# Early-fusion kernel: VectorE's scan and its product with C, each done in two instructions (two blocks, then one)

## The chip, the cores and the metric

The kernel runs on one core of one Trainium2 chip. The metric is the device time of one execution in microseconds, from several runs of the same program. One more execution is taken with the hardware profiler on; its trace gives all rows below. Engines are named as in the profile: PE is TensorE (PEld its weight loads), DVE is VectorE, ACT is ScalarE, POOL is GpSimd, SP is SyncE, which issues most DMAs.

## The reference, cut to what matters

32 images are cut into patches and embedded (L = 274 positions of width 192 with the text). A normalised copy goes through a selective-scan layer with 384 inner channels, 16 states and two directions, then through a router with 8 experts. The change touches the selective scan only:

```python
def step(h, inp):
    d_t, u_t, b_t, c_t = inp
    dA = jnp.exp(d_t[..., None] * A)
    h = h * dA + (d_t * u_t)[..., None] * b_t[:, None, :]
    y_t = jnp.einsum('bdn,bn->bd', h, c_t)
    return (h, y_t)
...
y_scanned = y_dirs[0] + jnp.flip(y_dirs[1], axis=1)
y_gated = y_scanned * z
```

For each channel and each state n, h follows a recurrence over the 274 positions; y is the sum over n of h times C, and the second direction runs from the last position to the first.

## The kernel before

**Units.** The 384 channels lie as J = 3 blocks of 128 partitions, one behind the other in the free dimension. One unit is one state n of one direction k: u = 16 k + n, so a batch (one image) has UN = 32 units. In a unit all three blocks are treated together. Each block has LP = 275 columns, a zero column ahead of its 274 positions. A scan over 825 columns therefore starts anew at each block: the zero column of both inputs makes the state zero there. In the direction k = 1 the same columns are read backwards.

**Who does what in a unit.** ScalarE computes dA = exp(delta * A) into the PSUM tile da_ps (L776, three instructions of 274 columns, one per block), which has two slots, u % 2. GpSimd computes du * B into dbu_s (L546, two units in one instruction), eight slots, four units ahead. VectorE scans (L1115): `state = da * state + dbu`. Ten units of a batch are GpSimd's (n = 1, 4, 7, 10, 13 of each direction): there the scan's output replaces dbu_s, and GpSimd multiplies it by C into hp (L558). In the other 22 units (VectorE's) the output replaces da_ps, and VectorE itself multiplies the 3 x 274 columns by C into hc (L1126), a ring of four slots. TensorE adds hc (L958) and hp (L953) into the PSUM tile y_ps with a product by the identity, in two halves of columns.

**Order.** Each engine has its queue written out by hand, `body(i, p, g)` for batch i, a loop over the 32 units. All waiting is on counting semaphores. On VectorE a unit is `scan(i, u)` and, in VectorE's units, `times_c(i, u, p)`. The scan waits for dbu_ok (GpSimd) and da_ok (ScalarE) and raises scan_ok. The product waits for hc_free (TensorE, four units of VectorE back) and for scan_ok, its own engine's last scan, and raises hc_full. ScalarE's `exps` for unit u waits for hc_full of unit u - 2 where that is one of VectorE's, else for its scan_ok, since both share a slot of da_ps. GpSimd's `times_b` waits for scan_ok of the units that held its slots, and its `times_c` for scan_ok of its unit. At u = 0 VectorE does the gate of the batch before (L1103), yg = y_ps * z, behind unit 0's product. It waits for TensorE's last sums of that batch.

**Beside the units** TensorE, ScalarE and GpSimd prepare the next batches and finish the last one, at units given by tables (`USES`, `SG_AT`, `SOFT_AT`, `LN_AT`): patch embedding (L884), input projection with the convolution (L899, taken by ScalarE in L637), the projections for dt, B and C (L924, L928), z (L915), the output projection (L934, L937, taken in L640), the sigmoid (L753 to L762), softplus (L743, L746), two layer norms. GpSimd also does delta (L516), du (L521) and u (L529). SyncE loads the rows of B and C, broadcast to 128 partitions, once per direction and batch.

Behind the 32 batches comes the expert part: routing on VectorE, then 76 tiles of 128 rows, gathered and scattered by indirect DMA.

Of the kernel before, what the change touches and what calls it, by code (L numbers as in the profile page):

```python
# [5 lines left out]
def early_fusion_kernel(nc: bass.Bass, patches, txt, convT, conv_bias, cls, pos, inT, dw_rows, dw_b, xpT, dtT, dt_b,  # L6
                        a_logs, d_skip, outT, router_w, router_b, w_head, w_rest, w3, out):
    f32, bf16, u32, i32 = mybir.dt.float32, mybir.dt.bfloat16, mybir.dt.uint32, mybir.dt.int32
    ALU, ACT, AX = mybir.AluOpType, mybir.ActivationFunctionType, mybir.AxisListType
# [7 lines left out]
    L = NPOS + NTXT  # L17
    J = outT.shape[1]
# [23 lines left out]
    with top:  # L42
        def sem(name):
            return top.enter_context(nc.semaphore(name))
# [60 lines left out]
        LP = L + 1  # L105
        POOL_N = [n for n in range(NS - 2) if n % 3 == 1]
        NP = len(POOL_N)
        ND = NS - NP
        RING = 4
        RINGP = 2  # L110
        HALVES = [(0, 512), (512, J * L)]
        SLOTS = 8
        AHEAD = 4
# [9 lines left out]
        hc = sb(s2, "hc", [128, RING, J * L])  # L123
        hp = sb(s2, "hp", [128, RINGP, J * L])
        yg = sb(s2, "yg", [128, J, L])
        rows_bc = [sb(s2, f"rows_bc{k}", [128, 2, NS, L]) for k in range(2)]
        b_all = [rows_bc[k][:, 0, :, :] for k in range(2)]
        c_all = [rows_bc[k][:, 1, :, :] for k in range(2)]
        dbu_s = sb(s2, "dbu_s", [128, SLOTS, J, LP])
        ps2 = ExitStack()  # L130
        da_ps = ps(ps2, "da_ps", [128, 2, 1024])
# [89 lines left out]
        dbu_ok = sem("dbu_ok")  # L221
        da_ok = sem("da_ok")
        scan_ok = sem("scan_ok")
        hc_full = sem("hc_full")
        hc_free = sem("hc_free")
        hp_full = sem("hp_full")
# [102 lines left out]
        def is_first(i):  # L329
            return isinstance(i, int) and i == 0  # L330
# [7 lines left out]
        def on_pool(u):  # L338
            return u % NS in POOL_N
# [4 lines left out]
        def dve_units(i, u):  # L344

            return 2 * ND * i + sum(1 for v in range(u) if not on_pool(v))
# [135 lines left out]
        def _(gp):  # L482
# [67 lines left out]
            def times_c(i, u):  # L550
# [4 lines left out]
                m = pool_units(0, u)  # L555
                if not (is_first(i) and m < RINGP):
                    gp.wait_ge(hp_free, pool_units(i, u) - RINGP + 1)
                gp.tensor_tensor(hp[:, m % RINGP, :].rearrange("p (j t) -> p j t", j=J), dbu_s[:, u % SLOTS, :, 1:LP],  # L558
                                 c_all[k][:, n:n + 1, :].to_broadcast([128, J, L]), ALU.mult).then_inc(hp_full, 1)
# [310 lines left out]
        def _(pe):  # L870
# [76 lines left out]
            def add(i, u, p):  # L947

                last = u == LATE[-1]
                if on_pool(u):  # L950
                    pe.wait_ge(hp_full, pool_units(i, u) + 1)
                    for a, b in HALVES:
                        mm = pe.matmul(y_ps[:, a:b], ident[:, :], hp[:, pool_units(0, u) % RINGP, a:b], start=False, stop=last)  # L953
                    mm.then_inc(hp_free, 1)
# [116 lines left out]
        def _(dve):  # L1071
# [33 lines left out]
            def scan(i, u):  # L1105

                k = u // NS
                dve.wait_ge(dbu_ok, UN * i + u + 1)
                dve.wait_ge(da_ok, UN * i + u + 1)
                a = da_ps[:, u % 2, 0:J * LP]  # L1110
                b = dbu_s[:, u % SLOTS, :, :].rearrange("p j t -> p (j t)")
                o = b if on_pool(u) else a
                if k == 1:
                    a, b, o = a[:, ::-1], b[:, ::-1], o[:, ::-1]
                dve.tensor_tensor_scan(o, a, b, 0.0, ALU.mult, ALU.add).then_inc(scan_ok, 1)  # L1115

            def times_c(i, u, p):
                k, n = u // NS, u % NS
                if n == 0:
                    dve.wait_ge(c_in[k], 16 * i + 16)  # L1120
                m = dve_units(0, u)
                if not (is_first(i) and m < RING):
                    dve.wait_ge(hc_free, dve_units(i, u) - RING + 1)
                dve.wait_ge(scan_ok, UN * i + u + 1)
                h = da_ps[:, u % 2, 0:J * LP].rearrange("p (j t) -> p j t", j=J)[:, :, 1:LP]
                dve.tensor_tensor(hc[:, (m + 2 * ND * p) % RING, :].rearrange("p (j t) -> p j t", j=J), h, c_all[k][:, n:n + 1, :].to_broadcast([128, J, L]), ALU.mult)\  # L1126
                   .then_inc(hc_full, 1)

            def body(i, p, g):
# [170 lines left out]
```

## Time and profile before

| what | value |
|---|---|
| median of 3 runs | 3203.05 us (3202.97 to 3203.28) |
| the profiled execution's own time | 3203.33 us |
| its span, first to last instruction | 3201.5 us |
| mean granted TensorE clock (share of 2.4 GHz) | 0.975 |
| instructions | 43945 |

The page has the busy time of each engine as a share of the span, then the span in 40 slices of about 80 us with the busy share in tenths. Further down it groups the instructions by line; a group's last part is the time for which its engine was idle just before them, and what ended it. The timeline lists each instruction with its start and its length in us; where an instruction's start lies before the end of the one above it on the same engine, the two overlap in the record.

### The profile page before, as it was taken

The page shows a single profiled execution, that of the slowest core. Times are in us where ns is not written, and L with a number is a line of the kernel's source. Part 1 is how long each engine was busy: PE and PEld are TensorE (multiplying, and loading weights), DVE is VectorE, ACT ScalarE, POOL GpSimd, SP SyncE. Part 2 cuts the span into 40 slices and gives each one's busy share as a digit, 9 for nine tenths or more (in the row PEclk, how much of TensorE's full clock was granted, in tenths as well). Part 3 has the DMA queues.
Part 4 walks back from the last instruction along what each step waited for, and adds up shares of the span by engine and source line. Part 5 has one row for each costly group of instructions (what it writes and reads, how often), then busy time and mean ns, then how long its engine had stood idle before and what let it go on. Part 6 is the DMA issues. An engine that isn't in the chain of part 4 may idle for free. (4 is left out here: it accounts for less than half of the span.)

```text
span 3201.5 us, 43945 instructions
## 1 busy us (share of the span) xinstructions
PE 2897.8 (91%) x11164; PEld 1807.1 (56%) x11164; DVE 2754.8 (86%) x2074; ACT 2299.8 (72%) x5804; POOL 2760.7 (86%) x1184
## 2 busy tenths in 40 slices
PE   6899999999999999999999999999999987389998
PEld 4455555555555555555555555555555553256665
DVE  1999999999999999999999999999999999732322
ACT  4778877877777777787777777777888875334433
POOL 3999999999999999999999999999999998434343
PEclk7999999999999999999999999999999999689999
DMA  5233333333333333333333333333333332312221
GB/s 176 105 128 133 133 126 122 122 132 133 133 127 117 119 121 123 132 133 131 124 133 133 133 133 131 131 124 121 123 129 133 125 122 89 77 53 62 63 60 49
DMA packets 72409, 375.30 MB, mean 117 GB/s; under 512 B 17738, under 2 KB 42884, under 8 KB 55492
## 3 DMA queue, kind: packets, MB, share of 16 engines
q1 hardware_dynamic: 63748, 351.30, 31.5%
q0 software_dynamic: 8512, 22.46, 2.4%
q8 instruction: 39, 0.64, 0.1%
q14 instruction: 110, 0.90, 0.1%
HBM read 343.01 MB, written 30.71 MB: 117 GB/s over the span
## 5 line engine op out<-in xcount | busy, mean ns | idle before, releaser
L546 POOL TENSOR_TENSOR dbu_s<-rows_bc,du 128x1644 f32<-128x1644 f32 x512 | 1728.6, 3387 | 36.2 <-POOL hp L558 23.0
L776 ACT ACTIVATE da_ps<-delta,a_neg 128x274 f32<-128x274 f32 x3072 | 1343.5, 479 | 446.6 <-DVE hc L1126 369.8
L1115 DVE TENSOR_TENSOR_SCAN da_ps<-da_ps,dbu_s 128x825 f32<-128x825 f32 x704 | 1314.1, 1867 | 47.6 <-ACT da_ps L776 47.6
L958 PE MATMUL y_ps<-hc,ident 128*128 128x512 f32 (+1 forms) x2816 | 1134.7, 527 | 120.1 <-DVE hc L1126 119.6
L958 PEld LDWEIGHTS y_ps<-hc,ident 128*128 128x128 f32 x2816 | 511.1, 192 | 602.4 <-issue 378.2
L1126 DVE TENSOR_TENSOR hc<-da_ps,rows_bc 128x822 f32<-128x822 f32 x704 | 714.7, 1015 | 75.0 <-DVE da_ps L1115 2.8
L558 POOL TENSOR_TENSOR hp<-dbu_s,rows_bc 128x822 f32<-128x822 f32 x320 | 569.2, 1779 | 56.3 <-DVE dbu_s L1115 56.0
L1115 DVE TENSOR_TENSOR_SCAN dbu_s<-da_ps,dbu_s 128x825 f32<-128x825 f32 x320 | 597.4, 1867 | 0.0
L953 PE MATMUL y_ps<-hp,ident 128*128 128x512 f32 (+1 forms) x1280 | 494.1, 508 | 0.0
L953 PEld LDWEIGHTS y_ps<-hp,ident 128*128 128x128 f32 x1280 | 243.1, 190 | 199.2 <-issue 153.6
L899 PE MATMUL misc<-hx,inT 96*128 96x274 f32 x1152 | 286.3, 399 | 2.1 <-DVE diag_d L1095 1.5
L606 POOL DMA_INDIRECT out<-o_s,idx_u x76 | 75.0, 987 | 211.8 <-DVE o_s L1230 207.5
L899 PEld LDWEIGHTS misc<-hx,inT 96*128 96x128 f32 x1152 | 221.8, 193 | 56.9 <-issue 1.8
L1221 DVE TENSOR_TENSOR act_s<-g,up_ps 128x512 f32<-128x512 f32 x76 | 52.3, 688 | 206.9 <-ACT g L857 206.9
L857 ACT ACTIVATE g<-up_ps 128x512 f32<-128x512 f32 x76 | 45.4, 598 | 208.4 <-PE up_ps L1045 208.4
L928 PE MATMUL misc<-dt_in,dtT_s 48*128 48x274 f32 x384 | 139.5, 447 | 13.8 <-ACT dt_in L659 9.4
L884 PE MATMUL misc<-convT_s,xt 128*99 128x192 f32 (+1 forms) x768 | 138.8, 332 | 8.6 <-DVE posb L1081 8.6
L1039 PE MATMUL up_ps<-rows_bc,xsT 128*128 x304 | 144.7, 599 | 0.3 <-issue 0.3
L915 PE MATMUL misc<-hx,inT_z 96*128 96x274 f32 x384 | 105.5, 411 | 37.1 <-ACT x2T L643 22.1
L884 PEld LDWEIGHTS misc<-convT_s,xt 128*99 128x99 f32 (+1 forms) x768 | 127.6, 169 | 19.9 <-DMA emb_bias<-in_conv_bias 8.6
L516 POOL TENSOR_TENSOR delta<-relx,absx 128x822 f32<-128x822 f32 x64 | 123.8, 1934 | 10.7 <-ACT absx L746 10.7
L521 POOL TENSOR_TENSOR du<-delta,u_s 128x822 f32<-128x822 f32 x64 | 115.5, 1804 | 6.9 <-POOL delta L516 2.9
(154 smaller groups left out, 2926.7 us busy)
## 6 DMA issues: line engine op xcount, KB each, us to landing
rows_bc<-bc_rows SPq DMA_DIRECT2D x128, 2192.0 KB, 8.9
xt<-in_patches SPq DMA_DIRECT2D x32, 591.0 KB, 3.8
h<-h_s SPq DMA_DIRECT2D x32, 222.8 KB
xh<-h SPq DMA_DIRECT2D x32, 222.8 KB
rows<-xh SPq DMA_DIRECT2D x32, 148.5 KB
rows<-xh SPq DMA_DIRECT2D x32, 147.0 KB
rows_bc<-in_w_head SPq DMA_DIRECT2D x1, 4096.0 KB, 12.1
rows<-xh SPq DMA_DIRECT2D x32, 115.5 KB
```

The costliest lines, as they stand in the source:

```text
L516: gp.tensor_tensor(delta[:, k, :, :], relx[:, :, :], absx[:, :, :], ALU.add).then_inc(delta_ok, 1)
L546: gp.tensor_tensor(dbu_s[:, s:s + 2, :, 1:LP], b_all[k][:, n:n + 2, :].unsqueeze(2).to_broadcast([128, 2, J, L]), du[:, k, :, :].unsqueeze ...
L558: gp.tensor_tensor(hp[:, m % RINGP, :].rearrange("p (j t) -> p j t", j=J), dbu_s[:, u % SLOTS, :, 1:LP], c_all[k][:, n:n + 1, :].to_broadc ...
L776: e = act.activation(da_ps[:, u % 2, LP * j + 1:LP * j + LP], delta[:, k, j, :], ACT.Exp, scale=a_neg[:, J * k + j, n:n + 1])
L884: mm = pe.matmul(m[0:ROWS[j], 0:D], xt[:, c, OFF[j]:OFF[j] + ROWS[j]], convT_s[:, c, :], start=(c == 0), stop=False)
L899: mm = pe.matmul(m[:, 0:L], inT3[:, h, w, 128 * j:128 * j + 128], hx[p][:, h, w:w + L], start=(h == 0 and w == 0), stop=(h == 1 and w == 2))
L928: mm = pe.matmul(m[:, 0:L], dtT_s[r, 128 * j:128 * j + 128], dt_in[r, :], start=True, stop=True)
L953: mm = pe.matmul(y_ps[:, a:b], ident[:, :], hp[:, pool_units(0, u) % RINGP, a:b], start=False, stop=last)
L958: mm = pe.matmul(y_ps[:, a:b], ident[:, :], hc[:, (dve_units(0, u) + 2 * ND * p) % RING, a:b], start=False, stop=last)
L1039: pe.matmul(up_ps[:, t % 2, n, :], xsT[t % 2][:, n, :], wh_s[:, n, bass.ds(e, 1), :].rearrange("p o h -> p (o h)"), start=True, stop=False)
L1115: dve.tensor_tensor_scan(o, a, b, 0.0, ALU.mult, ALU.add).then_inc(scan_ok, 1)
L1126: dve.tensor_tensor(hc[:, (m + 2 * ND * p) % RING, :].rearrange("p (j t) -> p j t", j=J), h, c_all[k][:, n:n + 1, :].to_broadcast([128, J, ...
```

## The change

In VectorE's 22 units of a batch the scan becomes two instructions: over the 550 columns of blocks 0 and 1, which raises a new semaphore part_ok, and over the 275 columns of block 2, which raises scan_ok. The product becomes two as well: 548 elements for blocks 0 and 1, behind hc_free and part_ok, then 274 for block 2, behind scan_ok; the second raises hc_full. The zero column at the start of each block makes the cut exact. GpSimd's ten units keep their one scan, and VectorE's queue keeps its order of units. JA is J - 1 = 2.

```diff
--- before.py
+++ after.py
@@ -108,6 +108,7 @@
         ND = NS - NP
         RING = 4
         RINGP = 2
+        JA = J - 1
         HALVES = [(0, 512), (512, J * L)]
         SLOTS = 8
         AHEAD = 4
@@ -221,6 +222,7 @@
         dbu_ok = sem("dbu_ok")
         da_ok = sem("da_ok")
         scan_ok = sem("scan_ok")
+        part_ok = sem("part_ok")
         hc_full = sem("hc_full")
         hc_free = sem("hc_free")
         hp_full = sem("hp_full")
@@ -1107,12 +1109,17 @@
                 k = u // NS
                 dve.wait_ge(dbu_ok, UN * i + u + 1)
                 dve.wait_ge(da_ok, UN * i + u + 1)
-                a = da_ps[:, u % 2, 0:J * LP]
                 b = dbu_s[:, u % SLOTS, :, :].rearrange("p j t -> p (j t)")
-                o = b if on_pool(u) else a
-                if k == 1:
-                    a, b, o = a[:, ::-1], b[:, ::-1], o[:, ::-1]
-                dve.tensor_tensor_scan(o, a, b, 0.0, ALU.mult, ALU.add).then_inc(scan_ok, 1)
+                if on_pool(u):
+                    parts = [(0, J * LP, scan_ok)]
+                else:
+                    parts = [(0, LP * JA, part_ok), (LP * JA, J * LP, scan_ok)]
+                for lo, hi, signal in parts:
+                    x, y = da_ps[:, u % 2, lo:hi], b[:, lo:hi]
+                    o = y if on_pool(u) else x
+                    if k == 1:
+                        x, y, o = x[:, ::-1], y[:, ::-1], o[:, ::-1]
+                    dve.tensor_tensor_scan(o, x, y, 0.0, ALU.mult, ALU.add).then_inc(signal, 1)
 
             def times_c(i, u, p):
                 k, n = u // NS, u % NS
@@ -1121,9 +1128,12 @@
                 m = dve_units(0, u)
                 if not (is_first(i) and m < RING):
                     dve.wait_ge(hc_free, dve_units(i, u) - RING + 1)
+                h = da_ps[:, u % 2, 0:J * LP].rearrange("p (j t) -> p j t", j=J)[:, :, 1:LP]
+                o = hc[:, (m + 2 * ND * p) % RING, :].rearrange("p (j t) -> p j t", j=J)
+                dve.wait_ge(part_ok, dve_units(i, u) + 1)
+                dve.tensor_tensor(o[:, 0:JA, :], h[:, 0:JA, :], c_all[k][:, n:n + 1, :].to_broadcast([128, JA, L]), ALU.mult)
                 dve.wait_ge(scan_ok, UN * i + u + 1)
-                h = da_ps[:, u % 2, 0:J * LP].rearrange("p (j t) -> p j t", j=J)[:, :, 1:LP]
-                dve.tensor_tensor(hc[:, (m + 2 * ND * p) % RING, :].rearrange("p (j t) -> p j t", j=J), h, c_all[k][:, n:n + 1, :].to_broadcast([128, J, L]), ALU.mult)\
+                dve.tensor_tensor(o[:, JA:J, :], h[:, JA:J, :], c_all[k][:, n:n + 1, :].to_broadcast([128, J - JA, L]), ALU.mult)\
                    .then_inc(hc_full, 1)
 
             def body(i, p, g):
```

## Rows read from the trace of the kernel before

**Rows 1.** The page: busy us and shares; busy tenths in 40 slices.
```profile
PE 2897.8 (91%) x11164; PEld 1807.1 (56%) x11164; DVE 2754.8 (86%) x2074; ACT 2299.8 (72%) x5804; POOL 2760.7 (86%) x1184
...
DVE  1999999999999999999999999999999999732322
```

**Rows 2.** The gates (L1103): durations, first and last start, waits.
```profile
L1103 DVE TENSOR_TENSOR yg<-y_ps,z_s x32: 1014/1015/1016, 155.2 to 2729.0; 128x822 f32<-128x822 f32 x32
...
  PE y_ps L953: 12.5, 32
```

**Rows 3.** Timeline of VectorE, 1500 to 1510 us: start us, us, engine, line, what.
```profile
1500.01 1.87 DVE L1115 TENSOR_TENSOR_SCAN dbu_s<-da_ps,dbu_s 128x825 f32<-128x825 f32 x1
1501.79 1.86 DVE L1115 TENSOR_TENSOR_SCAN da_ps<-da_ps,dbu_s 128x825 f32<-128x825 f32 x1
1503.76 1.02 DVE L1126 TENSOR_TENSOR hc<-da_ps,rows_bc 128x822 f32<-128x822 f32 x1
1504.68 1.87 DVE L1115 TENSOR_TENSOR_SCAN da_ps<-da_ps,dbu_s 128x825 f32<-128x825 f32 x1
1506.66 1.01 DVE L1126 TENSOR_TENSOR hc<-da_ps,rows_bc 128x822 f32<-128x822 f32 x1
1507.59 1.87 DVE L1115 TENSOR_TENSOR_SCAN dbu_s<-da_ps,dbu_s 128x825 f32<-128x825 f32 x1
```

**Rows 4.** The page's groups: busy us, mean ns, idle before, releaser.
```profile
L1126 DVE TENSOR_TENSOR hc<-da_ps,rows_bc 128x822 f32<-128x822 f32 x704 | 714.7, 1015 | 75.0 <-DVE da_ps L1115 2.8
```

**Rows 5.** VectorE groups by shape; last, L1086 in the timeline.
```profile
L1086 DVE TENSOR_TENSOR inT<-inT_x,dwr 96x384 f32<-96x384 f32 x6 | 2.9, 547 | 7.5 <-DMA rw_s<-in_router_w 7.5
...
L1175 DVE TENSOR_TENSOR_SCAN cum<-keep,cnt 128x776 f32<-128x776 f32 x1 | 1.8, 1774 | 0.0
...
L1156 DVE TENSOR_TENSOR lg<-lg,rb_s 128x768 f32<-128x768 f32 x1 | 1.0, 959 | 14.0 <-ACT lg L645 14.0
...
L1162 DVE TENSOR_TENSOR best<-best,outside 128x96 f32<-128x96 f32 x1 | 0.3, 259 | 0.0
...
L1181 DVE TENSOR_TENSOR_SCAN ends<-ones,pad_f 128x8 f32<-128x8 f32 x1 | 0.2, 177 | 0.0
...
15.87 2.89 DVE L1086 TENSOR_TENSOR inT<-inT_x,dwr 96x384 f32<-96x384 f32 x6 [7.52 <-DMA rw_s<-in_router_w]
```

**Rows 6.** Scans with da_ps, 1200 to 2200 us: duration ns min/median/max.
```profile
L1115 DVE TENSOR_TENSOR_SCAN da_ps<-da_ps,dbu_s x266: 1858/1874/1874, 1198.2 to 2199.2; 128x825 f32<-128x825 f32 x133
...
L1115 DVE TENSOR_TENSOR_SCAN dbu_s<-da_ps,dbu_s x121: 1866/1866/1870, 1201.2 to 2197.5; 128x825 f32<-128x825 f32 x121
```

**Rows 7.** Timeline of VectorE, two memsets of one element at the start.
```profile
1.53 0.06 DVE L1074 MEMSET c_eps<- 99x1 f32 x1
1.54 0.06 DVE L1075 MEMSET c_sat<- 128x1 f32 x1
```

**Rows 8.** Timeline behind a gate; last, TensorE's busy us (x) in a window.
```profile
1575.27 0.49 ACT L637 ACTIVATE relx<-misc,dwb 128x274 f32<-128x274 f32 x1 [1.34 <-PE misc L899]
...
1575.66 1.31 ACT L776 ACTIVATE da_ps<-delta,a_neg 128x274 f32<-128x274 f32 x3
...
1577.19 1.86 DVE L1115 TENSOR_TENSOR_SCAN da_ps<-da_ps,dbu_s 128x825 f32<-128x825 f32 x1
...
1583.16 1.30 ACT L776 ACTIVATE da_ps<-delta,a_neg 128x274 f32<-128x274 f32 x3
...
1584.77 1.86 DVE L1115 TENSOR_TENSOR_SCAN da_ps<-da_ps,dbu_s 128x825 f32<-128x825 f32 x1
...
1564.00:1586.00 22.00, 22.00 (x89) 1.00 0.39 127
```

**Rows 9.** Waits of GpSimd, 400 to 2600 us; timeline ahead of unit 30.
```profile
POOL hp L558 <- DVE dbu_s L1115: 34.6, 27, 1.6
...
1549.66 3.38 POOL L546 TENSOR_TENSOR dbu_s<-rows_bc,du 128x1644 f32<-128x1644 f32 x1 [0.22 <-POOL hp L558]
...
1557.78 1.86 DVE L1115 TENSOR_TENSOR_SCAN da_ps<-da_ps,dbu_s 128x825 f32<-128x825 f32 x1
```

## The prediction

> **What bounds the kernel now.** I read the page's busy shares and slices first [rows 1]. No engine has a share of 100%: TensorE has 91%, VectorE and GpSimd 86% each. But the slices split the span. From the second to the 34th VectorE stands at nine tenths or more; only the last sixth, the expert part, leaves it mostly idle. The change lies in the long stretch, so what counts is who sets the pace there. The gates, one a batch, give that pace: 32 of them from 155.2 to 2729.0 us, 2573.8 / 31 = 83.03 us a batch [rows 2].
>
> Next, VectorE's own timeline [rows 3]. Scans and products follow one another with one kind of hole. Behind a scan that keeps its result for GpSimd (output dbu_s) the next scan starts 1.78 to 1.79 us after it, though the record is 1.87 long: the end of one lies over the start of the next. Behind a scan whose product VectorE takes itself (output da_ps) the product starts 1.97 us after it. From the product to the next scan it is 0.93 us, again less than its record of 1.01. So VectorE is never kept waiting by ACT, GpSimd or TensorE for a unit's data in these rows; it waits for its own scan's semaphore. The groups say the same for the whole run: 704 products, 75.0 us of idle in front, 0.107 us each, of which the profile gives only 2.8 us a releaser, VectorE itself [rows 4]. VectorE sets the pace of the 32 batches, 22 such units in each, and a saving per unit counts 704 times unless a partner runs out of room.
>
> **Removed: the hand-over.** After the change the product of blocks 0 and 1 waits only for the first scan, with the scan of block 2 (275 columns) running in between, and the product of block 2 waits for that scan behind the larger product. Either wait ends 0.19 us behind the point at which the engine could start another instruction: 0.085 of overlap lost (the product's 1.015 less 0.93, and the scan's 1.87 less 1.78 to the same within the rows' last digit) plus 0.107 of idle. The cover is the short scan, 275 x 2.08 = 0.57 us, for the first, and the product of 548 elements, 0.57 us, for the second. Both exceed 0.19, so I put the waits at nothing and the removed term at 0.19 us a unit. If the cover failed, each wait would cost up to these 0.19.
>
> **Added: one scan start and one product start.** Columns are the same in sum (550 + 275 = 825, 548 + 274 = 822), so only the fixed part of an instruction counts twice. Scan: 776 elements took 1774 ns and 8 took 177 [rows 5], 2.08 ns an element; 825 x 2.08 = 1.715, and the start-to-start time 1.78 leaves 0.067. One that writes da_ps is 0.008 longer than one that writes dbu_s (1874 against 1866), and one that follows another scan is 0.016 shorter (1858 against 1874) [rows 6], which leaves 0.059. Product: 768 elements took 959 ns and 96 took 259, 1.042 ns an element. Six of 384 elements took 2.89 us together [rows 5]: (2.89 - 0.547) / 5 = 0.469 each start to start, less 0.400 for the elements, 0.069. Added: 0.128 us a unit. The bounds: two memsets of a single element started 0.01 us apart [rows 7], so 0.02 for both is the low end. The high end is each added instruction at its whole record without its elements, 0.160 for the scan of 8 and 0.159 for the product of 96, 0.32 in all. I take 0.128, since its rows are the same operations at nearly these sizes, queued without a wait.
>
> **Sum for VectorE.** 0.192 - 0.128 = 0.064 us a unit, 704 x 0.064 = 45.1 us. Order, semaphores of GpSimd and ScalarE (scan_ok, hc_full) and DMAs are as before: both still fire at a unit's last scan and last product, so no queue is moved past another. The new semaphore part_ok has VectorE alone as its reader; behind that wait on VectorE's queue stand the two products and the next scan.
>
> **What the partners take back.** At the gate VectorE waits for TensorE's last sum of the batch (12.5 us over 32) [rows 2]. Two sums follow the last product and only unit 0 of the next batch lies beside them, so unit 0's saving becomes a longer wait: 31 x 0.064 = 2.0 us lost. Behind the gate TensorE works without a hole, 22.00 us busy in a window of 22, and ScalarE waits for it (1.34 us ahead of L637 at 1575.27). ScalarE's three exponentials for unit 5 end at 1576.97 and VectorE scans it at 1577.19, 0.22 later; those for unit 8 end at 1584.46, the scan is at 1584.77, 0.31 later [rows 8]. I take it that 0.11 of that is the least a semaphore needs, about what the hole between VectorE's scan and its product is. Units 2, 3, 5 and 6 save 0.26 together, so unit 8 would come 0.06 too early: 32 x 0.06 = 1.9 us lost. GpSimd waits for VectorE once a batch, 34.6 us in a window of 2200 us, which is 1.3 us a batch [rows 9]. VectorE would gain 1.28 a batch after these losses. So GpSimd's room is just used up, and behind it stands a cushion: the products for unit 30 end at 1553.04, the scan that reads them starts at 1557.78, 4.7 us later [rows 9]. I put GpSimd at nothing.
>
> 45.1 - 2.0 - 1.9 = 41.2 us. The profiled execution took 3203.33 us (span 3201.5 and 1.8 around it), which gives 3162.1; it stands 0.3 over the median of the runs, so 3161.8, rounded to 3162. The expert part starts as much earlier and keeps its length.
>
> **A rule that speaks against it.** The rows show the overlap of one VectorE instruction with the next, 0.085 us, where the second has no wait on the first [rows 3]. The Trainium skill ("VectorE: DVE Perf Modes", section "The DRAIN you can't avoid") says that every VectorE operation pays for emptying the pipe whatever the semaphores, and that one should lower the count of operations and not of semaphores. By that rule nothing is removed and 0.128 a unit is added, 90 us in all, 3293 us. The trace differs for scan to scan and product to scan; it has no row of a scan followed by a product without a wait.
>
> **Rivals.** A, slower: the scan-to-product hand-over stays, because a product behind a scan starts only when that scan has written all, wait or no wait. Place: between the short scan and the larger product. Price: at least 0.085 + 0.03 a unit comes back; with it 0.192 - 0.128 - 0.115 = -0.051, 704 x 0.051 = 36 us, 3239. With the whole 0.192 it is the 3293 above. It decides from a remainder of 0.064 us. For it: no row shows this pair without a wait. Against it: both other pairs overlap. 0.12. B, still faster: TensorE and ScalarE, full in a batch's first half [rows 8], let VectorE gain only in units 16 to 31. That is 11 of 22 units, 22.5 us, 3181. For it: no hole on TensorE from the gate on. Against it: the two waits I could find leave 0.22 and 0.31 us of room. 0.10. C, no change: the queue takes the product late, so that about 0.064 of the hand-over stays, 3203. This is also the case in which the change doesn't do what it says. 0.06. The forecast keeps 0.72.
>
> **Numbers.** Differences under 0.2%, 6 us, can't be told from none. Faster: 0.72 + 0.10 = 0.82; same 0.06; slower 0.12. The low end: if the added starts cost 0.02, VectorE would save 0.17 a unit, but GpSimd's room of 1.3 us in 31 batches plus the cushion of 4.7 ends the gain at 45 us, 3158; with 8 us for GpSimd's own spread, 3150. The high end takes in B and some us over it, 3188. C and A, 0.18, stay outside.
>
> **What would show it.** VectorE's timeline: four instructions a unit, starts 1.21, 0.63, 0.64 and 0.35 us apart, in all 2.84 where it was 2.91; idle in front of the products near zero. The gates 81.7 us apart, with a wait of about 0.4 us at each. GpSimd's wait of 1.3 us gone. Wrong if the larger product starts over 0.7 us behind the short scan (A), if VectorE waits for da_ps on ScalarE in many units (B), or if GpSimd's dbu_s is what scans wait for.

## The result and the profile after

The change takes 3163.5 us (median of 4 runs, 3161.9 to 3165.42) where the kernel before takes 3203.16 on the same chip: a ratio of 0.9875, with a 95% interval of 0.9858 to 0.9892 (intervals stand in brackets from here on). That is the forecast's 3162 to within 2 us, and 39.7 us or 1.2% faster. The way to it was only in part the one that was forecast: two terms of the sum were wrong in opposite directions and nearly cancelled.

The profiled execution took 3161.9 us (span 3160.1). From its page, the busy rows, VectorE's 40 slices and one row of the DMA queues:

```profile
PE 2878.3 (91%) x11164; PEld 1800.1 (57%) x11164; DVE 2758.6 (87%) x3482; ACT 2301.9 (73%) x5804; POOL 2760.5 (87%) x1184
...
DVE  1999999999999999999999999999999999722222
...
q14 instruction: 174, 1.42, 0.1%
```

VectorE has 1408 instructions more and almost the same busy time [rows 1]. The last row counts packets and megabytes of the queue that brings instructions: 174 packets here. It will matter below.

The gates (L1105 now), their waits behind them:

```profile
L1105 DVE TENSOR_TENSOR yg<-y_ps,z_s x32: 1002/1014/1016, 152.7 to 2687.5; 128x822 f32<-128x822 f32 x32
...
  PE y_ps L955: 5.8, 14
  issue: 5.1, 6
```

The stretch of 31 batches is 2534.8 us long, 81.77 a batch, where it was 2573.8 [rows 2]. So 39.0 us of the gain lie between the first gate and the last, and 2.5 us ahead of the first (152.7 against 155.2): together the 41.4 us by which the two profiled executions differ, 1.7 more than the medians do. From the last gate to the end of the span it is 472.6 us, and was 472.5: the expert part only moved.

VectorE's timeline, for the same stretch as [rows 3]; the first and last rows hold two scans that touch, merged into one row:

```profile
1501.15 1.92 DVE L1122 TENSOR_TENSOR_SCAN da_ps<-da_ps,dbu_s 128x550 f32<-128x550 f32 x2
1502.98 0.71 DVE L1134 TENSOR_TENSOR hc<-da_ps,rows_bc 128x548 f32<-128x548 f32 x1
1503.61 0.42 DVE L1136 TENSOR_TENSOR hc<-da_ps,rows_bc 128x274 f32<-128x274 f32 x1
1503.95 1.86 DVE L1122 TENSOR_TENSOR_SCAN dbu_s<-da_ps,dbu_s 128x825 f32<-128x825 f32 x1
1505.74 1.91 DVE L1122 TENSOR_TENSOR_SCAN da_ps<-da_ps,dbu_s 128x550 f32<-128x550 f32 x2
```

The hole ahead of the product is gone: it now starts 0.09 us before the end of the pair of scans (1501.15 + 1.92 = 1503.07, against 1502.98). The groups of all four shapes (busy us, mean ns, idle before, releaser) say so for the whole run:

```profile
L1122 DVE TENSOR_TENSOR_SCAN da_ps<-da_ps,dbu_s 128x550 f32<-128x550 f32 x704 | 911.6, 1295 | 79.2 <-ACT da_ps L778 73.9 <-POOL dbu_s L548 4.6 <-issue 0.4
...
L1122 DVE TENSOR_TENSOR_SCAN da_ps<-da_ps,dbu_s 128x275 f32<-128x275 f32 x704 | 500.9, 712 | 0.0
...
L1134 DVE TENSOR_TENSOR hc<-da_ps,rows_bc 128x548 f32<-128x548 f32 x704 | 498.0, 707 | 0.0
...
L1136 DVE TENSOR_TENSOR hc<-da_ps,rows_bc 128x274 f32<-128x274 f32 x704 | 300.2, 426 | 0.0
```

The 75.0 us ahead of the products [rows 4] are 0.0. But the larger scan has 79.2 us of idle in front. In the steady stretch, 160 to 2650 us, VectorE's waits have two rows for it, 31.0 us of the 79.2 (us, times, longest). Most of the rest, 47.5 us, is the wait for the first exponentials at the start of the run, which was 47.6 us before:

```profile
DVE da_ps L1122 <- ACT da_ps L778: 26.4, 12, 2.5
...
DVE da_ps L1122 <- POOL dbu_s L548: 4.6, 12, 0.4
```

**How the 39.0 us come about.** A start-to-start time runs from one instruction's start to the next one's. Mean start-to-start times of 29 batches from the middle of both traces give the unit. Before: scan to product 1.974 us, product to the next start 0.930, together 2.904. After: 1.204 from the larger scan to the smaller, 0.621 to the larger product, 0.628 to the smaller one, 0.346 to the next start where no batch ends in between, together 2.799. That is 0.105 less, 22 x 0.105 = 2.31 us a batch and 74 us in all. The gates show what became of it. VectorE's loop runs two batches a turn, 12 turns of it lie between the gates, and 7 batches are written out. A turn's two batches take 83.16 and 80.78 us, a written-out one 81.03; before all stood near 83.03. So the undisturbed batch has the full saving (2.25 of 2.31), and once a turn, that is once per pass through the loop, about 2.4 us are handed back, 12 x 2.38 = 28.6 us. From here on this hole is called the gap.

One such place, in the timeline (the last bracket is the idle time and its named releaser):

```profile
1538.85 1.31 ACT L778 ACTIVATE da_ps<-delta,a_neg 128x274 f32<-128x274 f32 x3
...
1540.48 0.42 DVE L1136 TENSOR_TENSOR hc<-da_ps,rows_bc 128x274 f32<-128x274 f32 x1
...
1540.94 1.32 ACT L778 ACTIVATE da_ps<-delta,a_neg 128x274 f32<-128x274 f32 x3 [0.78 <-DVE hc L1136]
...
1543.03 1.31 DVE L1122 TENSOR_TENSOR_SCAN da_ps<-da_ps,dbu_s 128x550 f32<-128x550 f32 x1 [2.12 <-ACT da_ps L778]
```

The last row names ScalarE as what ended the wait, and it is the wrong name. The exponentials that this scan needs are those of 1538.85, which ended at 1540.16; the ones of 1540.94 belong to the next unit. VectorE's sequencer tells more (DVEq in the rows: the waits, register work and branches that stand between the engine's own instructions). Its rows at the loop's end in this place:

```profile
L367 DVEq COMPARE_BRANCH  x1: 63/63/63, 1540.1 to 1540.1; - x1
L367 DVEq FUSED_REGOPS  x1: 74/74/74, 1542.8 to 1542.8; - x1
```

and in the kernel before, at the same branch:

```profile
L365 DVEq COMPARE_BRANCH  x1: 56/56/56, 1562.8 to 1562.8; - x1
...
L365 DVEq FUSED_REGOPS  x1: 74/74/74, 1563.0 to 1563.0; - x1
```

From the branch back to the next sequencer instruction it is 2.7 us where it was 0.2. And the queue for instructions carried 174 packets where the page of before has `q14 instruction: 110, 0.90, 0.1%`. In the packed traces these packets are 8192 bytes each, but for a few small ones. Between 1.5 us ahead of a branch back and 3.6 us behind it two of them start in the kernel before, and four or five after the change. The queue serves all engines, so this doesn't say whose instructions a packet holds. The change made VectorE's loop longer, 387 instructions of the compiled program instead of 334.

The second thing is GpSimd. Its waits between 400 and 2600 us after the change:

```profile
POOL dbu_s L548 <- POOL hp L560: 23.5, 107, 0.2
POOL hp L560 <- DVE dbu_s L1122: 5.6, 11, 0.6
```

The 34.6 us for VectorE [rows 9] are down to 5.6. What is left is mostly its wait for its own last instruction (the first row), 0.22 us at a time.

Two theories at this point. **Theory 1**: the gap is VectorE's instructions being fetched anew at the branch back, because the loop no longer stays where the sequencer keeps it. **Theory 2**: a partner ends the gain, ScalarE's or GpSimd's work arriving late, and the gap only shows where. Beside them stood the question whether the split as such gave the saving, and which part of it.

### The profile page after: what moved, and what is told of

It reads as the page before. It is cut to its first block and busy times, and to the rows that moved or that the text cites. A ratio compares the mean times of both kernels' runs of the same rounds, so it can differ in the third digit from the quotient of the medians.

```text
span 3160.1 us, 44898 instructions
## 1 busy us (share of the span) xinstructions
PE 2878.3 (91%) x11164; PEld 1800.1 (57%) x11164; DVE 2758.6 (87%) x3482; ACT 2301.9 (73%) x5804; POOL 2760.5 (87%) x1184
## 5 line engine op out<-in xcount | busy, mean ns | idle before, releaser
L1122 DVE TENSOR_TENSOR_SCAN da_ps<-da_ps,dbu_s 128x550 f32<-128x550 f32 (+1 forms) x1408 | 1348.4, 1003 | 79.2 <-ACT da_ps L778 73.9
L1134 DVE TENSOR_TENSOR hc<-da_ps,rows_bc 128x548 f32<-128x548 f32 x704 | 498.0, 707 | 0.0
L1136 DVE TENSOR_TENSOR hc<-da_ps,rows_bc 128x274 f32<-128x274 f32 x704 | 300.2, 426 | 0.0
```

The source lines that it names most:

```text
L1122: dve.tensor_tensor_scan(o, x, y, 0.0, ALU.mult, ALU.add).then_inc(signal, 1)
L1134: dve.tensor_tensor(o[:, 0:JA, :], h[:, 0:JA, :], c_all[k][:, n:n + 1, :].to_broadcast([128, JA, L]), ALU.mult)
L1136: dve.tensor_tensor(o[:, JA:J, :], h[:, JA:J, :], c_all[k][:, n:n + 1, :].to_broadcast([128, J - JA, L]), ALU.mult)\
```

## The experiments

### The loop's length and place

**lean_after** shortens VectorE's loop to 317 instructions. GpSimd's products come in pairs, so dbu_ok is asked once a pair, and so is hc_free:

```diff
-                dve.wait_ge(dbu_ok, UN * i + u + 1)
+                if u % 2 == 0:
+                    dve.wait_ge(dbu_ok, UN * i + u + 2)
...
-                if not (is_first(i) and m < RING):
-                    dve.wait_ge(hc_free, dve_units(i, u) - RING + 1)
+                if m % 2 == 0 and not (is_first(i) and m < RING):
+                    dve.wait_ge(hc_free, dve_units(i, u) - RING + 2)
```

> The changed kernel with fewer wait instructions on VectorE: dbu_ok is waited for in even units only (GpSimd raises it by two), hc_free at every second of VectorE's products, one unit earlier. Its loop over two batches has 317 VectorE instructions instead of 387 (334 before the change); the work is the same. Theory 1 (the 2.1 us in front of unit 0, once per turn of the loop, is VectorE fetching its loop's first instructions again because the loop grew from 334 to 387): the gap falls to below 0.5 us, 13 turns x about 2.3 us = 30 us less, near 3134 us. Theory 2 (it is a late exponential of ScalarE, as the trace's releaser says): the gap stays, near 3163 us.

Measured: 3159.06 against 3203.94, 0.9859 [0.9843, 0.9876]. VectorE's waits:

```profile
DVE da_ps L1123 <- ACT da_ps L778: 23.5, 10, 2.5
```

The gap stays, 2.8 to 3.0 us from the branch to the next sequencer instruction. A limit on the length alone, which the first two traces put between 334 and 387, falls: 317 has the gap and 334 has not. The 4.6 us for which the profile named dbu_s and GpSimd are gone as well, which is about what the kernel gains. GpSimd does the same work here and is only asked half as often, so in the change these waits were not shown to be for its data.

**shift_after** leaves the loop alone and moves it, by waits that have long been met, ahead of the batches (256 waits, which the compiler packs into 128 instructions):

```diff
+            for _ in range(256):
+                dve.wait_ge(set2, SET2)
```

> The changed kernel, with 128 more wait instructions on VectorE ahead of the first batch, where VectorE waits 47 us anyway. The loop keeps its 387 instructions but starts 128 later in the stream. If the loop's length decides: no change, 3163 us. If its place against blocks of 256 instructions decides (the Trainium skill, Runtime: NRT & Kernel Launch, Instruction fetch mechanics, names a window of two such blocks): the gap goes away, near 3134 us.

Measured: 3163.99, 0.9873 [0.9857, 0.9889], the gap as it was, 26.3 us in 12 places. At 387 instructions this move doesn't help.

**pad_before** is the kernel before, its scans and products whole, with its loop lengthened to 399 by waits that are met:

```diff
             def scan(i, u):
+                for _ in range(2):
+                    dve.wait_ge(pads, 2)
```

> The kernel before, with extra waits for a semaphore that was raised long ago, in each unit ahead of the scan; they lie behind the running instruction. VectorE's loop has 399 instructions instead of 334. Theory 1 (loop length): a gap of about 2.1 us once per turn of the loop, and some tenths in units 5 to 8, 13 x 2.3 = 30 us: near 3233 us. Theory 2 (ScalarE late because VectorE is faster): VectorE is not faster here, so no gap, 3203 us.

Measured: 3241.79 against 3203.94, 1.0116 [1.0099, 1.0133]. Its waits:

```profile
DVE da_ps L1117 <- issue: 40.6, 12, 3.6
```

The kernel before gets a gap in the same 12 places and now the profile names no engine for it. No partner has less to do or more: theory 1. A turn's two batches take 86.0 and 82.97 us, so the batch without the gap is as before. The gap is longer than in the change, 3.4 us of idle on the mean where I had put 2.1, and so the time came out 9 us above the expected 3233.

**before_shift** is the sharper test, the kernel before with nothing in the loop touched, 64 instructions placed ahead of it (the two lines of shift_after with range(128)), so that the loop begins at instruction 306 of VectorE's program instead of 242:

> The kernel before with 64 more wait instructions ahead of the first batch; its loop keeps 334 instructions and starts at 306 instead of 242. Theory 1 (blocks of 128): the loop now spans four blocks, a gap of 2 to 3 us appears once per turn, 13 x 2.3 = 30 us, near 3233 us. Theory 2 (the gap belongs to the faster VectorE): 3203 us.

Measured: 3223.83 against 3204.84, 1.0059 [1.0043, 1.0076]: 19 us lost to where the loop lies, and 9 us below the expected 3233. Each gap of 2.0 us takes away the 0.31 us that VectorE waits at the gate behind it. Two rows of its views, waits and queues:

```profile
DVE da_ps L1115 <- ACT da_ps L776: 24.5, 12, 2.1
```

```profile
q14 instruction: 171, 1.40, 0.1%
```

The same row with the same wrong name as after the change, the same packets, and no scan or product split. This shows that the gap comes from the place and length of the loop and not from a partner. That the engine spends it on fetching instructions is what the packets speak for; no row shows the fetch itself.

**lean_shift** puts lean_after's loop of 317 instructions 64 later, at 344:

> lean_after (317 instructions in VectorE's loop, which still had the gap) with 64 more wait instructions ahead of the first batch, so that the loop starts at instruction 344 of VectorE's stream and not at 280. Theory 1 (a loop keeps its instructions on the engine when it spans at most three blocks of 128, counted from an offset of 44 to 64 that fits the six kernels so far): the gap in front of unit 0 goes from 2.2 us to below 0.4. Theory 2 (any loop over some 300 instructions with four instructions a unit stalls): the gap stays. The time: if VectorE alone then sets the pace, 81.0 us a batch, near 3130 us; if GpSimd's own work sets it (its waits for VectorE were 0.2 us a batch in lean_after at 81.87 us a batch, so 81.7 us is its floor), near 3154 us, and VectorE's scans then wait for dbu_s.

Measured: 3156.07, 0.985 [0.9834, 0.9867]. The gap is gone, with 112 packets and 0.3 us from the branch on:

```profile
L367 DVEq COMPARE_BRANCH  x2: 56/56/56, 1536.2 to 1699.5; - x2
L367 DVEq FUSED_REGOPS  x2: 74/74/74, 1536.5 to 1699.8; - x2
```

With it went the 23.5 us of waits, yet the kernel gains 3 us on lean_after, too little for the two intervals to tell apart. The gates are 81.53 us apart over the whole stretch and 81.65 in the loop, where the mean with lean_after is 81.64. VectorE waits elsewhere:

```profile
DVE yg L1105 <- PE y_ps L955: 27.5, 26, 1.2
```

TensorE's last sum of the batch is late, behind a product of GpSimd's. GpSimd's waits in 400 to 2600 us:

```profile
POOL dbu_s L548 <- POOL hp L560: 21.0, 96, 0.2
...
POOL dbu_s L548 <- DVE da_ps L1123: 2.6, 12, 0.2
POOL dbu_s L548 <- DVE dbu_s L1123: 2.6, 12, 0.2
```

It waits for no one but itself, to 5.2 us in 27 batches, and even these are 24 waits of the same 0.22 us. So theory 2 holds too, one layer below: behind the gap stands GpSimd's own work of some 81.65 us a batch. I call it GpSimd's floor. In these 2200 us GpSimd is busy for 2166.0 and waits for itself for 28.7, which leaves 5.

### GpSimd's floor

**pool_order** is lean_shift with two steps of GpSimd's body in the other order, so that its own product for unit u - 1 goes ahead of the next pair's dbu_s:

```diff
-                    if u % 2 == 0 and is_unit(i, u + AHEAD):
-                        times_b(*unit_at(i, u + AHEAD))
                     if u and on_pool(u - 1):
                         times_c(i, u - 1)
+                    if u % 2 == 0 and is_unit(i, u + AHEAD):
+                        times_b(*unit_at(i, u + AHEAD))
```

> lean_shift with GpSimd's order changed inside a unit: its product with C of the unit before comes ahead of its product with B, so that the latter no longer waits 0.22 us for the instruction right in front of it (about four times a batch). If GpSimd's floor of 81.7 us a batch bounds lean_shift, this lowers it to about 80.9, and VectorE's 81.0 sets the pace: near 3132 us. If GpSimd does not bound, no change against lean_shift; if its product with C now waits for VectorE's scans instead, slower than lean_shift by up to 1 us a batch.

Measured: 3137.95 us against 3204.84, 0.9793 [0.9777, 0.9809], the fastest kernel of this study and faster than the change, whose interval ends at 0.9858. Gates, GpSimd's waits and VectorE's:

```profile
L1105 DVE TENSOR_TENSOR yg<-y_ps,z_s x32: 1014/1015/1016, 153.7 to 2663.4; 128x822 f32<-128x822 f32 x32
```

```profile
POOL hp L560 <- DVE dbu_s L1123: 15.3, 27, 0.7
```

```profile
DVE yg L1105 <- PE y_ps L955: 10.8, 26, 0.4
```

The gates are 80.96 us apart. GpSimd's waits for itself (21.0 us in 96) are gone from its list, it waits for VectorE again, and VectorE waits at the gate 10.8 instead of 27.5: the pace has gone back to VectorE. This shows the floor and what lifts it. It took 0.69 us off a batch in the loop (81.65 to 80.96), and GpSimd's waits for itself were 21.0 / 27 = 0.78. The new order also hands a batch's last product to TensorE earlier, which may be a part of the shorter wait at the gate; no run separates the two.

**pool_s128** is pool_order with the loop of 317 pushed on by another 64, to 408 (range(256)):

> pool_order with another 64 wait instructions ahead of the first batch: the loop of 317 starts at 408 instead of 344. If VectorE keeps at most three blocks of 128 instructions, the loop spans four again: the gap of about 2.2 us returns once per turn, 13 x 2 = 26 us, near 3164 us. If what decides is a window of two blocks of 256, which fits all ten kernels so far only for two positions of the first instruction (180 or 181), no gap: 3138 us.

Measured: 3159.8 against 3204.67, 0.986 [0.9843, 0.9876].

```profile
DVE da_ps L1123 <- ACT da_ps L778: 22.1, 10, 2.4
```

The gap is back with 172 packets, from nothing but the place, and with it 22 us. Beside lean_after (3159.06) the better order of GpSimd now gains nothing, as the loop's place alone gained 3. Together they gain 21. Gap and floor lie over one another, and whoever removes only one of them sees next to nothing.

The 14 traces set against the length and start of VectorE's loop, counted in the compiled programs:

| kernel | start | length | gap |
|---|---|---|---|
| before | 242 | 334 | no |
| before_shift | 306 | 334 | yes |
| after | 330 | 387 | yes |
| shift_after | 458 | 387 | yes |
| pad_before | 306 | 399 | yes |
| lean_after | 280 | 317 | yes |
| lean_shift, pool_order | 344 | 317 | no |
| pool_s128 | 408 | 317 | yes |
| no_cover | 344 | 316 | no |
| swap_before | 242 | 296 | no |
| early_before | 225 | 294 | no |
| scan_split, product_split | 236 | 272 | no |

A loop that lies within three aligned blocks of 128 instructions has no gap, if the count is off by 44 to 64 from where the blocks begin. Of the block sizes 16, 32, 64, 128, 256 and 512, with whole numbers of blocks, none but 128 fits every row, but odd sizes do, three blocks of 117 to 134 among them. That is a fit over these kernels, not a mechanism that was seen, and it is one for VectorE: TensorE's loop, with about 698 rows of weight loads and waits a turn, comes back in 0.3 us in the traces of before and after. What is shown is that a move by 64 instructions makes the gap (before to before_shift), takes it away (lean_after to lean_shift), and that 64 more bring it back (pool_s128).

The Trainium skill ("Runtime: NRT & Kernel Launch", section "Instruction fetch mechanics") says that a taken branch to a place outside the window of two pages of 256 instructions forces a fetch. The traces agree that the branch back is where it stalls. They don't agree with two pages of 256: no offset of the count makes such a window fit all rows of the table. The row that decides is pool_s128, without which two offsets were left.

### What the split itself gives

**no_cover** keeps the four instructions and takes away what they are for. On pool_order, the larger product waits for both scans:

```diff
-                dve.wait_ge(part_ok, dve_units(i, u) + 1)
-                dve.tensor_tensor(o[:, 0:JA, :], h[:, 0:JA, :], c_all[k][:, n:n + 1, :].to_broadcast([128, JA, L]), ALU.mult)
                 dve.wait_ge(scan_ok, UN * i + u + 1)
+                dve.tensor_tensor(o[:, 0:JA, :], h[:, 0:JA, :], c_all[k][:, n:n + 1, :].to_broadcast([128, JA, L]), ALU.mult)
```

> pool_order (the change, 317 instructions in an aligned loop, GpSimd's order changed) with all four instructions a unit, but the larger product waits for the second scan as well, so nothing lies over the hand-over. Theory 1 (the change gains by covering the hand-over): 0.085 of overlap comes back and 0.03 of idle in units without a wait for hc_free, 0.107 in the others, 0.153 on average; 704 x 0.153 = 108 us more than pool_order's 3138, near 3245 us. Theory 2 (shorter instructions are cheaper by themselves): near 3138 us.

Measured: 3256.57 against 3204.67, 1.0161 [1.0144, 1.0178], 118.6 us above pool_order, and 12 above the 3245 that I had put. Its products:

```profile
L1135 DVE TENSOR_TENSOR hc<-da_ps,rows_bc 128x548 f32<-128x548 f32 x704 | 513.0, 729 | 51.4
...
L1136 DVE TENSOR_TENSOR hc<-da_ps,rows_bc 128x274 f32<-128x274 f32 x704 | 305.1, 433 | 0.0
```

From the smaller scan to the larger product it is 0.784 us on the mean, where it was 0.621: 0.163 for one exposed hand-over. And there is a part that I had not priced: both products are longer, 729 and 433 ns instead of 707 and 426, and their two slots by 0.021 together. (0.163 + 0.021) x 704 = 129.5; the 11 us that are missing are room at the gate (15.9 us of waits there in pool_order, 9.1 here) and at unit 8, which a slower VectorE leaves unused. So the cover is worth all of the gain and more: with the same four instructions and no cover, the kernel loses to the one before.

**scan_split** keeps the two scans and has one product, behind both; **product_split** has one scan and keeps the two products. The edits, one after the other, both on pool_order's base without the waits ahead of the batches:

```diff
-                dve.wait_ge(part_ok, dve_units(i, u) + 1)
-                dve.tensor_tensor(o[:, 0:JA, :], h[:, 0:JA, :], c_all[k][:, n:n + 1, :].to_broadcast([128, JA, L]), ALU.mult)
                 dve.wait_ge(scan_ok, UN * i + u + 1)
-                dve.tensor_tensor(o[:, JA:J, :], h[:, JA:J, :], c_all[k][:, n:n + 1, :].to_broadcast([128, J - JA, L]), ALU.mult)\
-                   .then_inc(hc_full, 1)
+                dve.tensor_tensor(o, h, c_all[k][:, n:n + 1, :].to_broadcast([128, J, L]), ALU.mult).then_inc(hc_full, 1)
```

```diff
-                    parts = [(0, LP * JA, part_ok), (LP * JA, J * LP, scan_ok)]
+                    parts = [(0, J * LP, scan_ok)]
...
-                dve.wait_ge(part_ok, dve_units(i, u) + 1)
+                dve.wait_ge(scan_ok, UN * i + u + 1)
...
-                dve.wait_ge(scan_ok, UN * i + u + 1)
```

> pool_order's base with two scans and one whole product. The hand-over is open (0.153) and one product start, 0.058, is saved: +0.095 x 704 = 67 us over 3138, near 3205 us. From its start-to-start times the fixed part of the second scan comes by itself: 0.05 us expected.

> pool_order's base with one whole scan and two products, both behind it. The hand-over is open (0.153), one scan start, 0.05, is saved: +0.10 x 704 = 72 us over 3138, near 3210 us. The fixed part of the second product: 0.06 us expected.

Measured: scan_split 3214.44 against 3204.67, 1.0032 [1.002, 1.0045]; product_split 3224.36, 1.0061 [1.0045, 1.0078]. The unit's starts are 1.202, 0.784 and 0.931 apart in the first, 1.938, 0.646 and 0.350 in the second, 2.917 and 2.934 in sum against 2.799 with both. I had put 3205 and 3210, and both came out higher, by 9 and 14. Half of the change buys a start and keeps the hand-over, so either half alone is 76 to 86 us above pool_order and even slower than the kernel before. Only both together cover both hand-overs.

### What the 0.192 us were made of

**swap_before** is the kernel before with its two waits of the product in the other order, scan_ok first:

```diff
+                dve.wait_ge(scan_ok, UN * i + u + 1)
                 if not (is_first(i) and m < RING):
                     dve.wait_ge(hc_free, dve_units(i, u) - RING + 1)
-                dve.wait_ge(scan_ok, UN * i + u + 1)
```

> The kernel before, with the two waits ahead of the product in the other order: scan_ok first, hc_free second. Nothing else. Theory 1 (of the 0.107 us of idle between scan and product 0.075 are a wait instruction of its own, since the first six units of the run, which have no wait for hc_free, show 0.03): if the later wait is the one that stands alone, the idle falls to 0.03 in all 704 units, 53 us, less 5 us at the gate and at unit 8: near 3155 us. Theory 2 (the 0.107 us are the semaphore's own travel): 3203 us.

Measured: 3204.97 against 3203.94, 1.0001 [0.9992, 1.0011], no difference. Yet its timeline has two faces. In the loop:

```profile
1508.09 1.87 DVE L1115 TENSOR_TENSOR_SCAN da_ps<-da_ps,dbu_s 128x825 f32<-128x825 f32 x1
1510.08 1.01 DVE L1126 TENSOR_TENSOR hc<-da_ps,rows_bc 128x822 f32<-128x822 f32 x1
```

and in a batch that is written out:

```profile
2684.42 1.87 DVE L1115 TENSOR_TENSOR_SCAN da_ps<-da_ps,dbu_s 128x825 f32<-128x825 f32 x1
...
2686.33 1.01 DVE L1126 TENSOR_TENSOR hc<-da_ps,rows_bc 128x822 f32<-128x822 f32 x1
```

1.99 us from scan to product in the first, 1.91 in the second, idle 0.125 and 0.03, and 83.35 us a batch against 81.66. In the loop the scan_ok wait sits on the register instruction that works out hc_free's threshold (the trace has it at 1509.996, 0.04 us behind the scan's end), and that instruction lies between scan and product. A batch written out has constants there, and nothing. So the hole is not all hand-over.

**early_before** tests it: the kernel before, its hc_free wait ahead of the scan instead of behind it, and nothing split (20 instructions ahead of the batches keep the loop clear of the gap):

```diff
             def scan(i, u):
+                if not on_pool(u) and not (is_first(i) and dve_units(0, u) < RING):
+                    dve.wait_ge(hc_free, dve_units(i, u) - RING + 1)
...
-                if not (is_first(i) and m < RING):
-                    dve.wait_ge(hc_free, dve_units(i, u) - RING + 1)
```

> The kernel before with one wait moved: hc_free is waited for ahead of the unit's scan and not between scan and product (and 20 wait instructions ahead of the first batch to keep the loop in place). Scan and product stay whole. Theory 1 (of the 0.107 us between scan and product some 0.075 are an instruction for the other wait): the idle falls to 0.03, 704 x 0.07 = 50 us less, a few us back at the gate and at unit 8: near 3157 us, as fast as the changed kernel. Theory 2 (the semaphore takes 0.107): 3203 us. In swap_before the unrolled batches went from 82.97 to 81.66 us, which speaks for theory 1.

Measured: 3161.63 against 3204.84, 0.9866 [0.985, 0.9883]. Its product's group:

```profile
L1126 DVE TENSOR_TENSOR hc<-da_ps,rows_bc 128x822 f32<-128x822 f32 x704 | 714.0, 1014 | 28.7
```

28.7 us of idle instead of 75.0 [rows 4], 0.041 a product instead of 0.107. Two of a batch's 22 products still have a second wait, for the rows of C (units 0 and 16), and they serve as the control: they keep 0.104, and the other 20 have 0.035. The timeline has one of each:

```profile
1498.76 1.87 DVE L1117 TENSOR_TENSOR_SCAN da_ps<-da_ps,dbu_s 128x825 f32<-128x825 f32 x1
1500.73 1.01 DVE L1126 TENSOR_TENSOR hc<-da_ps,rows_bc 128x822 f32<-128x822 f32 x1
...
1503.45 1.86 DVE L1117 TENSOR_TENSOR_SCAN da_ps<-da_ps,dbu_s 128x825 f32<-128x825 f32 x1
1505.34 1.01 DVE L1126 TENSOR_TENSOR hc<-da_ps,rows_bc 128x822 f32<-128x822 f32 x1
```

One line moved can't be told from the whole split: the intervals of the two ratios overlap. That holds for the change with its gap; pool_order, without gap and floor, is 24 us faster. A product with two waits gets one of them as an instruction of its own, and in the kernel before that instruction stood between the scan's end and the product: the trace has it at 1503.689, 0.04 us behind the scan's end at 1503.65 and 0.07 ahead of the product. The hand-over proper is the rest, 0.085 of overlap and 0.035 of idle, 0.12 us.

## Why the prediction was right

The forecast was 3162 and faster, at 0.72 for its main case and 0.82 in all; it came out at 3163.5. By its steps:

- **What bounds the kernel**: right. VectorE set the pace, and 39.0 of the 41.4 us between the profiled executions lie between the gates.
- **Removed, 0.192 a unit**: right in size. Both covers held, with 0.0 us of idle in front of either product. Its name was wrong: "the hand-over" is 0.12 of it, and 0.072 is the wait instruction for hc_free, which can be had without a split (early_before). The least a semaphore needs, put at 0.11 from the same hole, is 0.035 between these two instructions.
- **Added, 0.128 a unit**: too large, and this is the larger of the mis-sized terms. The scan's start cost 0.043 (1.204 + 0.621 = 1.825 against 1.782 for a whole scan followed by something that doesn't wait), where I put 0.059. The product's start cost 0.044 (0.628 + 0.346 = 0.974 against 0.930), where I put 0.069. The price of 0.069 came from instructions at another place of the kernel; no_cover, whose products start on an idle engine, has 0.065 for it, so the rows weren't misread but priced another situation. A pair of products that stands in line behind a running instruction pays 0.021 less. In all 0.087 instead of 0.128: the saving is 0.105 a unit instead of 0.064, 74 us instead of 45, so the forecast of this saving was 29 us too small.
- **Gate and unit 8, 3.9 us given back**: right in place, too small in size, and not to be told apart in the change. Its gates waited 10.9 us [rows 2: 12.5], since VectorE comes late to 12 of them after a gap and then waits for nothing. In pool_order, the one kernel without gap or floor, the hole at a gate is 0.42 us against 0.31 before, some 3 us in all. Unit 8's scan starts 1.886 us behind unit 7's, where 1.782 is the rule, another 3 us. By difference it is 0.24 us a batch (22 x 0.105 = 2.31 less 83.03 - 80.96 = 2.07), 7 us in all.
- **"I put GpSimd at nothing"**: it held here, for a reason I didn't have. At 0.105 a unit VectorE gains over 2 us a batch where GpSimd's room was 1.3, and the cushion of 4.7 us can be used up only once. In the change the gap at each turn lets GpSimd catch up, so it cost nothing that shows; without the gap it took 18 of 21 us (lean_shift beside pool_order).
- **No step for the loop**: the sum took VectorE's 1408 added instructions as work to be done and never as a longer loop, and 28.6 us went to it. The row that could have warned is the count of instructions in the loop; nothing in VectorE's rows of before shows its limit, as there the branch takes 0.2 us. ScalarE's longer loop of 514 instructions already took 2.4 to 2.7 us at its branch there.

The sum with the measured terms, over the 31 batches between the gates: 31 x 2.25 = 69.8, less 12 x 2.38 = 28.6 for the loop's gaps, less 7 x 0.25 = 1.8 for the batches written out, 39.4, where 39.0 are measured. So the 29 us that the saving was forecast too small were set off by the 28.6 of the loop. These 28.6 are not what the loop's place alone costs: with the gap away the floor of GpSimd would have held the gain at some 46 us between the gates (lean_shift, 2573.8 - 2527.4), and only pool_order has 64 (2573.8 - 2509.7). Either of the two, gap or floor, kept the gain near the forecast. The mechanism and the sign were right; the number within 2 us was also luck.

The rivals. A, that a product behind a scan waits for it anyway, is refuted: 0.621 us from the smaller scan to the larger product, under the 0.7 that I had named, with a record of 0.712 of the scan between. The overlap is 0.091 us. The rule of the Trainium skill ("VectorE: DVE Perf Modes", section "The DRAIN you can't avoid"), by which the count of operations and not of semaphores decides, isn't what these runs show: no_cover has the same operations as pool_order with a wait moved, and takes 118.6 us longer. The same section adds that a next operation that is not held starts earlier, and with that the 0.08 to 0.09 us agree by which each of the change's four instructions begins before the end of the one ahead. B, that only half of the units gain, is refuted by the batch of 80.78 us. Its idea, a partner that ends the gain, came true with another partner. C, no change, didn't come. I had listed three signs: starts of 1.21, 0.63, 0.64 and 0.35 (measured 1.204, 0.621, 0.628, 0.346), the gates 81.7 apart (81.77), and GpSimd's wait gone (5.6 of 34.6 left). The first two agree closely. But the four starts hide the mis-sized term: each is within 0.012 of its forecast, and their sum is 2.799 where 2.84 was forecast. The gates' mean didn't show the gap, since a mean of 31 batches hides two kinds of batches, 83.16 and 80.78. Of the signs of being wrong one stood in the rows, GpSimd's dbu_s as what scans wait for, 4.6 us; lean_after makes that name doubtful.

What stays open: why GpSimd's floor doesn't hold in the batches written out, most of which take 81.03 us after the change and in pool_order alike, and 81.14 to 81.18 in lean_shift, less than its 81.65 in the loop; what the engine does in the gap; and the rule for the loop's place beyond the kernels of the table. ScalarE's loop takes 2.4 to 2.9 us from its branch to the next instruction both before and after, and I tried nothing on it.

## What to carry to other kernels

Before splitting an instruction to hide a hand-over, look at what stands between it and its producer: here a second wait that could be asked for earlier was over a third of the hole (0.072 of 0.192), for one line moved. Count the instructions of a long engine's loop before and after a change and look at the branch back and at the instruction queue's packets; a gap once per turn whose named releaser had long been done points to the loop, and moving the loop can be worth half as much as the change (22 us from pool_s128 to pool_order). And where a fix alone gives nothing, test it together with the next bound: the loop's place gave 3 us, GpSimd's order nothing, and both together 21.

## What the runs showed of the hardware that I had not expected

- VectorE's branch back costs 0.2 to 0.3 us, or 2.7 to 3.2 in the kernels with the gap and 3.5 to 3.8 in pad_before, and 64 instructions ahead of the loop decide it: before 3204.84, before_shift 3223.83.
- A second wait on an instruction costs 0.072 us when it lies between two dependent VectorE instructions, and nothing that shows when it lies ahead of the first (early_before).
- A pair of products behind a running instruction is cheaper than one that finds the engine idle: 707 and 426 ns in the change, 729 and 433 in no_cover and 729 and 432 in product_split. Why isn't shown.
- GpSimd pays 0.22 us each time that it waits for its own product, 21.0 us in 96 waits, and reordering two of its steps took that off the path (lean_shift 3156.07, pool_order 3137.95).
